# The odd side steps of the last attention batch: behind the output product, and into the bank of the value products

## The edit

The odd steps use bank 5, in which the value product stands, and are issued behind the output product. The value product of the next turn now waits until the odd step's bank has been read. The transposes of the next turn wait only for the even step, and only in front of those into bank 4.

```diff
         def side_bank(n):
-            return bank[3] if n % 2 else bank[4]
+            return bank[5] if n % 2 else bank[4]
...
         # values(p)
                 pe.wait_ge(v_read, NT * (half + 1))
+                if side_done(2 * p):
+                    pe.wait_ge(side_read, side_done(2 * p))
...
         # transpose_probs(p, h)
-                if h == 0 and side_done(2 * p):
-                    pe.wait_ge(side_read, side_done(2 * p))
                 pe.wait_ge(exp_done, negs(p, h, 1))
                 if h:
                     pe.wait_ge(tr_read, 5 * p + 1)
                 transposed(h, bank[3], 0, 0).then_inc(tr_mm, 1)
                 if h:
                     pe.wait_ge(tr_read, 5 * p + 2)
+                elif side_done(2 * p - 1):
+                    pe.wait_ge(side_read, side_done(2 * p - 1))
                 transposed(h, bank[4], 1, 0)
...
         # the loop over the turns
                 if ahead:
                     scores(p + 1, 2)
+                project_out(p)
                 if 2 * p >= LAST and n + 1 in SIDE_TURNS:
                     side_step(n + 1)
-                project_out(p)
```

## The computation

```python
x = x + _L0_attn_ref(_layernorm(x), ...)            # 16 heads of 64, 512 x 512 scores
x = x + _L0_xattn_ref(_layernorm(x), ctx_768, ...)  # 4 heads, 32 context rows
x = x + _L0_ffn_ref(_layernorm(x), ...)             # 8 experts, argmax of the router
# self-attention, for each batch and head:
att = q @ k.T / 8, causal;  FF = cumsum(shifted relu(scores of head 0))
att = att - FF;  keep the 102 keys of lowest FF (and the diagonal)
y = softmax(att) @ v;  y = y @ W_proj.T + b_proj
# feed-forward:
expert = argmax(softmax(x @ Wr.T));  inter = gelu(x @ W1[expert] + b1[expert])
out = layernorm(inter @ Wo + bo + x) * gamma + beta
```

## Where the time went without the edit

| | before |
|---|---|
| median of 3 runs | 631.98 us (631.35 to 632.12) |
| profiled execution: time, span | 637.61 us, 634.8 us |
| PE busy | 571.6 us (90%) |
| DVE busy | 473.4 us (75%) |
| ACT busy | 360.1 us (57%) |
| 390 to 483 us of the span: PE busy, summed over its stretches | 77.51 us |

### One profiled run, no edit

How to read it: one execution, slowest core, us unless ns; L and a number is a source line. 1 busy time by engine, 2 the same in 40 slices (tenths; PEclk the granted TensorE clock), 3 DMA queues, 4 the chain that set the end, 5 groups by cost and what they waited for, 6 DMA issues and landing times. The chain is left out here.

```text
span 634.8 us, 11111 instructions
## 1 busy us (share of the span) xinstructions
PE 571.6 (90%) x3348; PEld 382.3 (60%) x3348; DVE 473.4 (75%) x1695; ACT 360.1 (57%) x921; POOL 218.4 (34%) x308
## 2 busy tenths in 40 slices
PE   2899479999979999979999998988969999999994
PEld 0556356666556666656666665654645777777774
DVE  4699999998599999588999646666745838566552
ACT  1464378887868888767888787665651131311201
POOL 3357627544323433323353335323430210201100
PEclk9999879999989999989999999999989999999998
DMA  8100000000000000000000000000000000000000
GB/s 307 63 1 2 1 1 2 2 1 2 2 1 1 2 2 1 2 1 2 0 2 2 1 2 0 2 2 1 1 1 0 2 1 17 1 0 17 1 17 17
DMA packets 4424, 7.55 MB, mean 12 GB/s; under 512 B 601, under 2 KB 3193, under 8 KB 4114
## 3 DMA queue, kind: packets, MB, share of 16 engines
q1 hardware_dynamic: 4370, 6.90, 3.2%
HBM read 5.85 MB, written 1.05 MB: 11 GB/s over the span
## 5 line engine op out<-in xcount | busy, mean ns | idle before, releaser
L625 ACT ACTIVATE prob<-neg,low 128x384 f32<-128x384 f32 (+3 forms) x256 | 140.8, 555 | 26.7 <-DVE low L1273 26.7
L850 PE MATMUL bank<-ident,prob 128*128 128x128 f32 x640 | 91.1, 284 | 17.4 <-DVE low L1273 9.5
L1235 DVE MATCH_REPLACE8 work<-best,work 128x131 f32<-128x131 f32 (+1 forms) x208 | 97.6, 480 | 0.0
L850 PEld LDWEIGHTS bank<-ident,prob 128*128 128x128 f32 x640 | 78.9, 147 | 29.9 <-DVE side_mark L1419 11.1
L630 ACT COPY probT<-bank 128x512 f32<-128x512 f32 x160 | 87.4, 587 | 10.9 <-PE bank L850 10.7
L1227 DVE MAX8 best<-work 128x8 f32<-128x131 f32 (+1 forms) x208 | 88.9, 483 | 0.7
L384 POOL TENSOR_TENSOR qkl<-qk,qkh 128x512 fp32r<-128x512 f32 x64 | 82.4, 1288 | 12.1 <-POOLq L354 11.9
L402 POOL CAST qkh<-qk 128x512 fp32r<-128x512 f32 x64 | 39.3, 615 | 121.0 <-ACT qk L585 121.0
L827 PE MATMUL bank<-probT,VP 128*64 128x128 f32 (+3 forms) x512 | 76.8, 442 | 0.0
L1273 DVE CUSTOM_DVE_ANT_0 neg<-bank,room 128x512 f32<-128x512 f32 (+3 forms) x128 | 55.8, 483 | 21.3 <-PE bank L815 21.3
L815 PE MATMUL bank<-qkh 64*128 64x512 f32 (+3 forms) x256 | 52.1, 403 | 15.9 <-DVE low L1273 12.0
(11 more groups left out here) (200 smaller groups left out, 1140.5 us busy)
## 6 DMA issues: line engine op xcount, KB each, us to landing
w<-in_w SPq DMA_DIRECT2D x1, 2048.0 KB
x<-in_x SPq DMA_DIRECT2D x4, 256.0 KB, 6.0
w_in<-in_w_in SPq DMA_DIRECT2D x1, 1024.0 KB, 5.6
out<-bias SPq DMA_DIRECT2D x4, 256.0 KB, 2.3
w_proj<-in_w_proj SPq DMA_DIRECT2D x1, 512.0 KB
w_in<-in_w_v SPq DMA_DIRECT2D x1, 512.0 KB
w<-in_w SPq DMA_DIRECT2D x1, 256.0 KB
xwq<-in_xwq SPq DMA_DIRECT2D x1, 64.0 KB
```

Source lines behind the costliest of these rows:

```text
L625: activation(tile(prob[h], t), tile(neg[h], t), ACT.Exp, scale=-1.0, bias=low[h][:, t:t + 1], accum_out=total[:, t, h:h + 1]).then_inc(exp ...
L850: ins = nc.tensor.transpose(to[:, first + (t - k) * P:first + (t - k + 1) * P], prob[h][:, QOFF[t] + k * P:QOFF[t] + (k + 1) * P], ident[: ...
L1235: v.match_replace(row, best[:, t, :], row, MARK).then_inc(pick_own[t], 1)
```

## Forecast, written ahead of the run

In the last attention batch most waits were taken to end on TensorE, with VectorE close behind. Gains 2.0 + 1.9 + 0.8 less costs 0.9 and 0.8 made 3.0 us, so 629.0 us, range 626.3 to 631.8.

## Measured

The edit hardly moved the run time (+0.47%).

| | before | after |
|---|---|---|
| median | 633.05 us (629.50 to 637.22, 22 runs) | 636.51 us (630.91 to 639.68, 22 runs) |
| ratio of after to before | | 1.0047, 95% interval 1.0029 to 1.0065 |
| profiled execution: time, span | 637.61 us, 634.8 us | 635.48 us, 633.8 us |

The change costs 0.47%, some 3.0 us (0.0047 x 633.05); the two medians lie 3.46 us apart. The two profiled spans stand the other way round: the first profile of before was taken in an execution (637.61 us) that is longer than any of the 22 timed ones. So before and after were each profiled once more, unchanged; the second profile of before comes from an execution of 632.70 us and is the one to compare with.

A forecast was written before the change was run, and what follows sets the result against it.

The forecast's parts named there:

- the price of the delay: Odd step behind the output product: result one output product later; 0.4 us each in turns 26 and 27, 0.9 at the end.
- The last turn's transposes leave the chain, 2.0 us.: Last turn: sixteen transposes leave the chain, 3.6 us less some 0.7 for GpSimd's copy; counted 2.0 for TensorE's lower clock.
- The wait and the slow matmuls of turn 28, 1.9 us.: Turn 28: TensorE's wait of 1.73 us goes, and the slow matmuls behind it; gain 1.9 us.
- The output product fills a wait in turn 25, 0.8 us.: Turn 25: the output product fills part of the 2.96 us wait for the normalised rows; gain 0.8 us.
- Two turns late by 0.4 us each.: Turns 26 and 27: VectorE waits one output product longer for the step's result, next turn's scores later; cost 0.4 us each.
- The end, 0.9 us late.: After the last turn: transposes follow the output product, so the product needing their copy comes about 0.9 us later.
- The way to the other side that I had named: VectorE's unshortened chain sets turns 26, 29 and 30; gains vanish, delays stay: 633.5 us; no chance of its own given.

## Afterwards

### Why the prediction was wrong

The main cause of the loss is the order: with the odd steps issued behind the output product but left in their old bank and with the old waits, the kernel took 638.27 us against 633.33 (ratio 1.0084, 5.3 us more); with the new bank and waits but the steps in front of the output product it took 632.00 us against 633.33 (ratio 0.9975, 1.6 us less). The whole change is 1.0047. I forecast 3.0 us faster; it came out 3.0 us slower.

The step that failed is the price of the delay. I had counted the order at 0.9 us net: 0.8 gained in turn 25, 0.8 lost in turns 26 and 27 and 0.9 at the end. In the runs it costs 5.3 us alone and 4.6 on top of the new bank. I had counted the new bank at 3.9 us of gain; the runs give 1.6, with an interval (0.9954 to 0.9996) that ends just below 1, and its one profile gives no gain.

Point by point, by the second profile of before (an execution of 632.70 us) and the profiles of after; a stretch such as 28 to 29 runs from the spread of the inverses of turn 28 (the inverses of the softmax sums, transposed on TensorE) to that of turn 29:

- *The last turn's transposes leave the chain, 2.0 us.* The spread of the inverses comes 2.49 us nearer to that of the turn before (15.28 to 12.79 us). The mechanism was right, but it was not kept: from the reciprocal to the value product only 1.32 us is left (5.49 to 4.17 us), because the transposes had been what TensorE did at the low clock (granted clock 0.55 over them in before, 1.00 behind them); now the mask's product (1.90 us instead of 1.03, at 0.50) and the value product (2.71 instead of 2.37, at 0.87) run there.
- *The wait and the slow matmuls of turn 28, 1.9 us.* This term failed: 28 to 29 fell by 0.20 us, from 14.15 to 13.95. Three things took it. The slow matmuls (0.64 us where others take 0.40) belonged to that one execution, whose clock was low there; in the second profile of before the same stretch runs at 0.40 us and takes 1.54 us less. VectorE ends that turn: TensorE's wait of 1.73 us for the mark (VectorE's sign that it has read a side step's bank) became one of 1.69 us for the scores. And the late result lengthens VectorE's side: with the odd steps in front of the output product again the same stretch took 13.09 us, so the new bank is worth 1.06 us here and the order takes 0.86 of it.
- *The output product fills a wait in turn 25, 0.8 us.* It measured 0.90 us.
- *Two turns late by 0.4 us each.* Of the sum's terms this one was mis-sized most plainly: the turns grew by 0.85 and 1.17 us. I took under half of the output product's length as the delay, but in after the odd step starts 0.97 us behind the product (404.57 to 405.54 us), and VectorE, in program order, idles 0.86 and 1.61 us for its result and only then goes on to the work that the next turn's scores wait for. With the order put back the first of the two turns is 14.25 us again; with the order alone it is 15.11, as in the change. The second is 15.72 with the order put back, against 15.25 before and 16.42 in the change, so 0.70 of its 1.17 us is the order; the rest stays open, since the two profiles of before differ by as much there (14.73 and 15.25). Turn 29 to 30, which I had put at nothing, loses 0.50 us, and by the same two runs it is the order too (11.65 and 12.15).
- *The end, 0.9 us late.* From the value product to the first product of the feed-forward part it is 4.13 us before and 6.07 after, 1.94 us late. Before, the transposes of the last step ran while VectorE still waited for the value product, and its copy followed the scaling at once (0.69 us from start to start). Now the output product, the transposes and the copy come one after the other (2.46 us). With the steps in front again this way is 4.88 us, so 1.19 of the 1.94 us is the order.
- *Left out: the clock falls at the start of the feed-forward part.* TensorE idles 3.16, 0.80 and 0.99 us in turn 31. In the first 8 us behind that the granted clock was 0.80 on the mean, against 1.00 in before (1.2 and 2.4 GHz are its two levels); it was at the low level from about 483.4 to 486.3 us, 5 us into the part, and the matmuls there take 0.63 us and not 0.40. The part is 1.46 us longer. This comes with the new bank, not with the order: with the steps in front of the output product again the part took 146.94 us, with the order alone 145.37. With matmuls put into the idle time it is 145.31 us and not 146.92, but the timed ratio moved only from 1.0047 to 1.0037, within both intervals.

The windows of the first 8 us of the feed-forward part (stretch, its us, busy us and instructions of PE, PEld, DVE, ACT, POOL, then granted clock, DMA share, GB/s), in the first profile of before (the second has the same 7.54 us, 35 matmuls and 1.00):

```profile
482.50:490.50 8.00, 7.54 (x35) 4.40 (x33) 5.15 (x9) 1.80 (x3) 0.00 (x0) 1.00 0.00 0
```

and in after:

```profile
478.40:486.40 8.00, 7.44 (x29) 4.76 (x30) 5.11 (x9) 1.22 (x2) 0.00 (x0) 0.80 0.00 0
```

About as many microseconds of TensorE are busy in both, with 29 matmuls done against 35: busy time alone would not show the loss.

The sum of what was measured: -0.90 + 0.85 + 1.17 - 0.20 + 0.50 - 2.49 + 3.13 + 1.46 = +3.5 us, by the traces; the 3.13 is the stretch from the last spread of the inverses to the feed-forward part. The way to the other side that I had named, VectorE's order taking the gains while the delays stay, came nearest. The delays stayed in turns 26, 27 and 29 and the gain of turn 28 went; the gain in front of turn 31 stayed in part, and the clock was not in it. I had given it 1.5 us of loss (633.5 against 631.98), and 3.0 were measured.

What stays open: how much of the loss the clock makes (with the idle time filled the traces give back 2.7 us, the runs 0.6), and whether VectorE's idling could be won back. Doing its expert-weight splits before the late result left turns 26 to 28 together at 45.23 us against 45.48: a cast took 1.09 us and not 0.42 in two of them, TensorE's scores and GpSimd's copy of the inverses came later, and the kernel took 639.17 us against 632.75. That VectorE's idling is how the order costs its time is read from the traces; no run shows it by itself.

### What to carry to other kernels

A wait that is taken off one engine's queue is worth only what the next wait behind it leaves, so follow the turn to the engine that ends it before counting the wait as gain. When a result is issued later so that something else can go first, price the delay at the engine that takes it: in program order that engine stands still for the whole of it, and pushes all that it does behind. And put no term of a sum on rows of one execution that is longer than the timed ones: compare slow matmuls with the same shape at the full clock first.

### What the runs showed of the hardware

Two executions of the same kernel can differ by more than this change: before ranged from 629.50 to 637.22 us. Up to turn 25 the code of before and after is the same, and yet its spread of the inverses came at 387.16 and 383.73 us in the two profiles of before. Behind that point the two profiles of after repeat every stretch to 0.02 us, though their spans are 633.8 and 635.7 us.

TensorE's clock fell though no idle stretch in the 10 us ahead was longer than 0.99 us: in after it was back at 1.00 from 473 to 483 us, with waits of 0.80, 0.99 and 0.56 us in that time, and then 0.50 from 484 to 486 us, in the midst of dense matmuls. With matmuls that nobody reads put into those waits, and into the one of 3.16 us before them, it stayed at 1.00.

A cast of 512 elements on VectorE took 1.09 us instead of 0.42 while GpSimd ran a tensor-tensor operation of 1.28 us; it ended 0.28 to 0.29 us behind that operation, in both of the two cases. The Trainium skill, "SBUF — State Buffer", section "SBUF: two separate sides", says that the port pair which VectorE and GpSimd share is an exclusive lock, held for the whole instruction by whichever starts first, while the other fully blocks; on VectorE's side it names operations in a two-port mode or with two inputs in SBUF. The two long casts agree with that, by their 1.09 us and their ends behind GpSimd's; which mode a cast has, no run here shows.
